# Transfers of 2 MB instead of 1 MB in a context-block kernel that streams 16 samples through on-chip memory

### What is the reference?

```
n, c, h, w = x.shape                       # 16, 256, 128, 128
xf = x.reshape(n, c, h * w)
logits = jnp.einsum('ncs,c->ns', xf, w1) + b1
attn = jax.nn.softmax(logits, axis=-1)
pooled = jnp.einsum('ncs,ns->nc', xf, attn)
ctx = jnp.einsum('oc,nc->no', w2, pooled) + b2
return x + ctx[:, :, None, None]
```

### Which lines change?

A transfer of x or of the output now takes a group of two chunks: 2 MB with rows of 8 KB, in 12 slots of 2 MB; the compute still goes by chunks of 1024. A store waits for the context of both chunks, and a load waits for the store one group back instead of two chunks back. The first sample is still loaded in pieces of 1 MB, each with a semaphore of its own, and the first group of the last sample is stored in two halves. The two small transfers of w1 and b1 are issued by ScalarE's queue instead of SyncE's.

```diff
@@ -30,17 +15,20 @@
     HALVES = C // P
     CHUNK = 1024
     CHUNKS = H * W // CHUNK
-    SLOTS = 24
+    GROUP = 2048
+    PER = GROUP // CHUNK
+    GROUPS = H * W // GROUP
+    SLOTS = 12
     BANK = 512
     LOGIT_BUFS = 3
     EXP_BUFS = 2
     ROUND = 3
     WARM_UPS = 12
     DONE = 16
-    LAG = 2
-    TOTAL = SAMPLES * CHUNKS
+    LAG = 1
+    TOTAL = SAMPLES * GROUPS
     LAST = SAMPLES - 1
-    assert (ROUND * CHUNKS) % SLOTS == 0 and (ROUND * CHUNKS) % LOGIT_BUFS == 0
+    assert (ROUND * GROUPS) % SLOTS == 0 and (ROUND * CHUNKS) % LOGIT_BUFS == 0
     assert CHUNKS % EXP_BUFS == 0 and LAST % ROUND == 0
 
     x_v = x.rearrange("n (h p) a b -> p n h (a b)", p=P)
@@ -53,7 +41,7 @@
         def sem(name):
             return ctx.enter_context(nc.semaphore(name))
 
-        xs = sb("xs", [P, SLOTS, HALVES, CHUNK])
+        xs = sb("xs", [P, SLOTS, HALVES, GROUP])
         exps = sb("exps", [P, EXP_BUFS, CHUNK])
         products = sb("products", [P, EXP_BUFS, HALVES, CHUNK])
         w1_cols = sb("w1_cols", [P, HALVES])
...
@@ -135,47 +131,62 @@
                     sp.compute_val(value)
                 return value
 
-            def load(n, r, k, loads_before):
-
-                wait(sp, chunk_loaded[k], loads_before)
-                sp.dma_start(xs[:, slot(r, k)],
-                             x_v[:, bass.ds(n, 1), :, k * CHUNK:(k + 1) * CHUNK]).then_inc(chunk_loaded[k], DONE)
-
-            def stores_and_loads(n, r, first=0, end=CHUNKS):
+            def load(n, r, g, loads_before):
+
+                wait(sp, group_loaded[g], loads_before)
+                sp.dma_start(xs[:, slot(r, g)],
+                             x_v[:, bass.ds(n, 1), :, g * GROUP:(g + 1) * GROUP]).then_inc(group_loaded[g], DONE)
+
+            def early_load(k, lo, hi, landed):
+
+                at = k % PER * CHUNK
+                sp.dma_start(xs[:, slot(0, k // PER), :, at + lo:at + hi],
+                             x_v[:, 0, :, k * CHUNK + lo:k * CHUNK + hi]).then_inc(landed, DONE)
+
+            def stores_and_loads(n, r, first=0, end=GROUPS):
 
                 for m in range(3):
                     work_out((n + m) * (C * H * W) * 4)
                 dma_ends = [work_out((n + m) * DONE) for m in range(3)]
-                added = work_out((n + 1) * HALVES)
-                for k in range(CHUNKS):
-                    sp.wait_ge(chunk_added[k], added)
-                    sp.dma_start(out_v[:, bass.ds(n, 1), :, k * CHUNK:(k + 1) * CHUNK],
-                                 xs[:, slot(r, k)]).then_inc(chunk_stored[k], DONE)
-                    if first <= k < end:
-                        m, q = divmod(k - LAG, CHUNKS)
-                        sp.wait_ge(chunk_stored[q], dma_ends[m + 1])
-                        up, q = divmod(k - LAG + SLOTS, CHUNKS)
-                        load(n + up, (r + up) % ROUND, q, dma_ends[up])
-
-            with nc.allow_non_contiguous_dma(reason="256 weights and 128 times a bias"):
-                sp.dma_start(w1_cols[:, :], w1.rearrange("(h p) -> p h", p=P)).then_inc(w1_loaded, DONE)
-                sp.dma_start(neg_b1[:, :], b1.to_broadcast([P, 1])).then_inc(b1_loaded, DONE)
-
-            sp.dma_start(xs[:, 0, :, 0:BANK], x_v[:, 0, :, 0:BANK]).then_inc(first_bank_loaded, DONE)
-            sp.dma_start(xs[:, 0, :, BANK:CHUNK], x_v[:, 0, :, BANK:CHUNK]).then_inc(chunk_loaded[0], DONE)
-            for c in range(1, SLOTS):
-                if c == SLOTS - 1:
+                added = work_out((n + 1) * HALVES * PER)
+                for g in range(GROUPS):
+                    sp.wait_ge(group_added[g], added)
+                    sp.dma_start(out_v[:, bass.ds(n, 1), :, g * GROUP:(g + 1) * GROUP],
+                                 xs[:, slot(r, g)]).then_inc(group_stored[g], DONE)
+                    if first <= g < end:
+                        m, q = divmod(g - LAG, GROUPS)
+                        sp.wait_ge(group_stored[q], dma_ends[m + 1])
+                        up, q = divmod(g - LAG + SLOTS, GROUPS)
+                        load(n + up, (r + up) % ROUND, q, dma_ends[up - 1])
+
+            early_load(0, 0, BANK, first_bank_loaded)
+            early_load(0, BANK, CHUNK, early_loaded[0])
+            for k in range(1, CHUNKS):
+                early_load(k, 0, CHUNK, early_loaded[k])
+            for g in range(SLOTS - GROUPS):
+                if g == SLOTS - GROUPS - 1:
                     sp.wait_ge(w2_transposed, HALVES * HALVES)
-                load(c // CHUNKS, c // CHUNKS, c % CHUNKS, c // CHUNKS * DONE)
+                load(1, 1, g, 0)
             stores_and_loads(0, 0, first=LAG)
             with sp.Fori(0, LAST // ROUND - 1) as i:
                 for j in range(ROUND):
                     stores_and_loads(i * ROUND + (1 + j), (1 + j) % ROUND)
-            for n in range(LAST - ROUND + 1, SAMPLES):
-
-                stores_and_loads(n, n % ROUND, end=min(CHUNKS, TOTAL - SLOTS + LAG - n * CHUNKS))
-            for k in range(CHUNKS):
-                sp.wait_ge(chunk_stored[k], DONE * SAMPLES)
+            for n in range(LAST - ROUND + 1, LAST):
+
+                stores_and_loads(n, n % ROUND, end=min(GROUPS, TOTAL - SLOTS + LAG - n * GROUPS))
+
+            for k in range(PER):
+                sp.wait_ge(last_added[k], HALVES)
+                sp.dma_start(out_v[:, LAST, :, k * CHUNK:(k + 1) * CHUNK],
+                             xs[:, slot(LAST % ROUND, 0), :, k * CHUNK:(k + 1) * CHUNK]).then_inc(first_stored, DONE)
+            for g in range(1, GROUPS):
+                sp.wait_ge(group_added[g], SAMPLES * HALVES * PER)
+                sp.dma_start(out_v[:, LAST, :, g * GROUP:(g + 1) * GROUP],
+                             xs[:, slot(LAST % ROUND, g)]).then_inc(group_stored[g], DONE)
+            sp.wait_ge(first_stored, DONE * PER)
+            sp.wait_ge(group_stored[0], DONE * LAST)
+            for g in range(1, GROUPS):
+                sp.wait_ge(group_stored[g], DONE * SAMPLES)
 
         @block.gpsimd
         def _(pool):
...
             def chunk_logits(n, r, k):
-                if k > 0 or not isinstance(n, int):
-                    pe.wait_ge(chunk_loaded[k], DONE * (n + 1))
+                if not isinstance(n, int) and k % PER == 0:
+                    pe.wait_ge(group_loaded[k // PER], DONE * n)
                 buf = (r * CHUNKS + k) % LOGIT_BUFS
                 wait(pe, exp_ready, CHUNKS * n + k + 1 - LOGIT_BUFS)
                 for b in range(CHUNK // BANK):
-                    if k == 0 and isinstance(n, int):
-                        pe.wait_ge(first_bank_loaded if b == 0 else chunk_loaded[0], DONE)
+                    if isinstance(n, int):
+                        pe.wait_ge(first_bank_loaded if k + b == 0 else early_loaded[k], DONE)
                     part = slice(b * BANK, (b + 1) * BANK)
                     for h in range(HALVES):
-                        last = nc.tensor.matmul(logits[:, buf, part], neg_w1[:, h, :], xs[:, slot(r, k), h, part],
+                        last = nc.tensor.matmul(logits[:, buf, part], neg_w1[:, h, :], resident(r, k, h, part),
                                                 start=(h == 0), stop=(h == HALVES - 1))
                 last.then_inc(logits_ready, 1)
 
@@ -239,6 +250,9 @@
 
         @block.scalar
         def _(act):
+            with nc.allow_non_contiguous_dma(reason="256 weights and 128 times a bias"):
+                act.dma_start(w1_cols[:, :], w1.rearrange("(h p) -> p h", p=P)).then_inc(w1_loaded, DONE)
+                act.dma_start(neg_b1[:, :], b1.to_broadcast([P, 1])).then_inc(b1_loaded, DONE)
             act.dma_start(w2_rows, w2.rearrange("(h p) c -> p h c", p=P)).then_inc(w2_loaded, DONE)
             with nc.allow_non_contiguous_dma(reason="256 biases"):
                 act.dma_start(b2_cols[:, :], b2.rearrange("(h p) -> p h", p=P)).then_inc(b2_loaded, DONE)
@@ -258,9 +272,10 @@
 
             def add_context(n, r, k, halves=HALVES):
                 act.wait_ge(context_ready, n + 1)
+                added = last_added[k] if halves < HALVES and k < PER else group_added[k // PER]
                 for h in range(halves):
-                    nc.scalar.activation(xs[:, slot(r, k), h, :], xs[:, slot(r, k), h, :], ACT.Identity,
-                                         bias=context[:, r, h:h + 1], scale=1.0).then_inc(chunk_added[k], 1)
+                    nc.scalar.activation(resident(r, k, h), resident(r, k, h), ACT.Identity,
+                                         bias=context[:, r, h:h + 1], scale=1.0).then_inc(added, 1)
 
             def body(n, r):
 
...
@@ -337,8 +352,9 @@
             def add_context(n, r, k):
 
                 dve.wait_ge(context_ready, n + 1)
-                nc.vector.tensor_scalar(xs[:, slot(r, k), 1, :], xs[:, slot(r, k), 1, :], context[:, r, 1:2], None,
-                                        ALU.add).then_inc(chunk_added[k], 1)
+                added = last_added[k] if k < PER else group_added[k // PER]
```

(20 more changed lines are left out.)

### What did one profiled run look like?

The page is one execution under the profiler, slowest core; times in us unless marked ns, Lnnn a source line. Parts: engine busy times, 40 slices in busy tenths (PEclk is TensorE's granted clock), DMA queues, the critical chain, the costliest instruction groups (busy, mean ns, idle before and its releaser), DMA issues.

```text
span 1461.5 us, 9724 instructions
## 1 busy us (share of the span) xinstructions
PE 1046.1 (72%) x2204; PEld 431.4 (30%) x2204; DVE 938.4 (64%) x1701; ACT 829.0 (57%) x1025; POOL 0.7 (0%) x6
## 2 busy tenths in 40 slices
PE   9897778787778767677676677766766677666640
PEld 4343323233323223222232232322323222222220
DVE  6987777776777666565666565666656556555570
ACT  2386757666666646554555465554655555545562
POOL 0000000000000000000000000000000000000000
PEclk9999999999999998998999899999898989999975
DMA  9889999999999999999999999999999999999989
GB/s 358 339 309 420 419 420 420 420 420 420 421 420 420 421 412 345 330 339 341 341 364 366 360 350 348 359 356 359 365 354 333 339 333 338 341 327 335 335 322 394
DMA packets 140551, 537.65 MB, mean 368 GB/s; under 512 B 8912, under 2 KB 9168, under 8 KB 140496
## 3 DMA queue, kind: packets, MB, share of 16 engines
q1 hardware_dynamic: 139952, 536.91, 98.6%
q10 hardware_dynamic: 544, 0.26, 0.1%
HBM read 268.70 MB, written 268.44 MB: 368 GB/s over the span
## 4 chain that ended last, share of the span: by engine, by line
DMA 87%; DVE 5%; SPq 3%; ACT 1%; issue 1%; PE 1%; ACTq 0%; DVEq 0%
DMA out_dram<-xs 85%; DVE products L308 3%; SPq L141 2%; DVE logits L301 2%; DMA xs<-in_x_dram 2%; ACT xs L262 1%; PE logits L208 1%; PE mapped L219 0%; SPq L152 0%; ACTq L49 0%; ACT weights L256 0%; DVE w2T L295 0%; DVE weighted L321 0%; SPq L164 0%; SPq L162 0%
## 5 line engine op out<-in xcount | busy, mean ns | idle before, releaser
L208 PE MATMUL logits<-xs,neg_w 128*128 128x512 f32 x2048 | 1019.9, 649 | 323.5 <-DMA xs<-in_x_dram 290.9
L208 PEld LDWEIGHTS logits<-xs,neg_w 128*128 128x128 f32 x2048 | 405.5, 206 | 924.9 <-issue 783.0
L301 DVE TENSOR_SCALAR_CACHE_REDUCE logits<-logits,neg_b 128x1024 f32<-128x1024 f32 x256 | 330.7, 1292 | 446.0 <-PE logits L208 446.0
L308 DVE SCALAR_TENSOR_TENSOR products<-xs,exps 128x1024 f32<-128x1024 f32 x512 | 604.9, 1221 | 9.1 <-issue 9.1
L250 ACT ACTIVATE exps<-logits,neg_max 128x1024 f32<-128x1024 f32 x256 | 284.7, 1112 | 501.3 <-DVE logits L301 501.3
L262 ACT ACTIVATE xs<-xs,context 128x1024 f32<-128x1024 f32 x496 | 538.9, 1137 | 37.7 <-DVE context L333 37.7
L219 PE MATMUL mapped<-pooled,w2T 128*128 128x1 f32 x128 | 22.6, 298 | 45.4 <-DVE weighted L321 45.4
L250 ACT ACTIVATION_READ_ACCUMULATOR exps<-logits,neg_max 128x1 f32 x256 | 49.3, 193 | 0.0
L308 DVE DVE_READ_ACCUMULATOR products<-xs,exps 128x1 f32 x512 | 42.4, 83 | 0.0
L256 ACT ACTIVATE weights<-neg_max,neg_top 128x16 f32<-128x16 f32 x16 | 4.9, 308 | 63.8 <-DVE neg_top L316 63.8
L219 PEld LDWEIGHTS mapped<-pooled,w2T 128*128 128x128 f32 x128 | 21.8, 257 | 58.1 <-issue 58.1
(11 more groups left out here) (13 smaller groups left out, 4.9 us busy)
## 6 DMA issues: line engine op xcount, KB each, us to landing
out_dram<-xs SPq DMA_DIRECT2D x256, 1024.0 KB, 16.0
xs<-in_x_dram SPq DMA_DIRECT2D x255, 1024.0 KB, 14.5
xs<-in_x_dram SPq DMA_DIRECT2D x2, 512.0 KB, 6.2
xs<-in_L_conv_w_dram ACTq DMA_DIRECT2D x1, 256.0 KB, 3.3
w_cols<-in_L_conv_w_dram SPq DMA_DIRECT2D x1, 1.0 KB, 2.5
neg_b<-in_L_conv_b_dram SPq DMA_DIRECT2D x1, 0.5 KB, 3.1
b_cols<-in_L_conv_b_dram ACTq DMA_DIRECT2D x1, 1.0 KB, 2.9
```

The lines of the kernel that those rows point to most:

```text
L208: last = nc.tensor.matmul(logits[:, buf, part], neg_w1[:, h, :], xs[:, slot(r, k), h, part], start=(h == 0), stop=(h == HALVES - 1))
L301: nc.vector.tensor_scalar(y, y, neg_b1[:, 0:1], None, ALU.add, ALU.min, accum_out=neg_max[:, r, k:k + 1]).then_inc(min_ready, 1)
L308: last = nc.vector.scalar_tensor_tensor(out=products[:, k % EXP_BUFS, h, :], in0=xs[:, slot(r, k), h, :], scalar=1.0, in1=exps[:, k % EXP_ ...
```

### How fast was the old version?

| what | value |
|---|---|
| timed runs | 1446.36, 1476.0 and 1478.7 us; median 1476.0 us |
| profiled execution, first to last instruction (span; no other time is listed for it) | 1461.5 us |
| moved between memory and core | 268.70 MB read, 268.44 MB written; 368 GB/s over the span |
| busy: PE / DVE / ACT | 72% / 64% / 57% |
| chain that ended last: DMA / DVE / SyncE's queue | 87% / 5% / 3% |
| median from issue to landing: 1 MB store / load | 16.0 us / 14.5 us |

### What did the forecast say?

The prediction took the transfers, 537 MB through busy DMA engines, to bound the kernel: 1476 - 54 (slow stretches) + 8 (both ends) - 1 (small weights off SyncE's queue) = 1429 us, forecast as 1430 us, range 1345 to 1505.

### Did it help?

New time over old: 0.906, so faster.

The kernel after takes 1320.39 us (median of 4 runs, 1316.09 to 1321.3) against 1477.35 us before (median of 4, 1446.36 to 1486.99): a ratio of 0.906, with a 95% interval of 0.8987 to 0.9134. The profiled execution took 1320.31 us, and its span is 1318.5 us.

The account below looks back on a forecast made before the run.

Parts of the forecast that it names:

- The slow stretches at an estimated 370 GB/s: From 560 to 1400 us, 291 MB at 350 and 342 GB/s would go at 370: 840 us become 786, 54 less.
- The share of 0.99: DMA share in good and slow stretches alike, read as longer packets from memory contention between 4 KB reads and writes.
- the good stretch: From 110 to 530 us, 176 MB at 420 GB/s; no gain expected there from 8 KB rows.
- About 8 us at both ends: Added time: first 2 MB store waits for a second chunk, about 4 us; last load brings one more VectorE chunk, 4.5 us.
- The other side: Long transfers lock in the slow pattern: good stretch at 346 GB/s, 509 us instead of 420, total 1573; slower had chance 0.2.

### Why was the prediction right in its direction and wrong in its size?

**The outcome and its cause.** 1430 us was forecast (1345 to 1505), 1320.4 us was measured. The main cause is that the change ended a lasting loss of rate in the stream of transfers: from 530 us to the last load it went at 348 GB/s before and at 417 GB/s after, which is about 145 of the 157 us gained. The loss came with the order in which SyncE waits and issues, and longer rows alone do not prevent it. In the kernel before, the first and the last of the 16 DMA engines to land a transfer are 2.7 us apart from 120 us on and 9.7 us from 520 us on, nearly all of it because one engine lands far behind the other 15, and nothing in the program brings them together again. Ahead of each load SyncE lets the queue down to the 4 MB behind the awaited store (a load, a store, a load and a store of 1 MB), which at 420 GB/s are 10 us. As the spread nears that, the rate falls: 409 GB/s at 7.2 us, 383 at 8.7, 341 at 9.7. It does not recover. One edit that adds only a wait shows that the loss can be undone so: the kernel before with one extra wait per sample, for the store one place back, kept the spread at 2.4 to 4.5 us, had no slow stretch, and took 1339.5 us instead of 1469.8. That it is the spread, against what is queued, through which the waits act, is the reading that fits all runs: a spread of 9.2 us cost nothing with 6 MB queued (420 GB/s), one of 8.7 us cost 37 GB/s with 4 MB. It was not isolated by an edit of its own. The kernel after keeps the spread at 3.2 to 6.7 us and has no slow stretch.

**The slow stretches at an estimated 370 GB/s, 54 us less.** This step failed, in size and in reason. No row gave the 370; it stood for some relief in memory by longer rows. The term measured about 145 us instead of 54, so nearly all of the lost rate came back. And longer rows did not bring it by themselves: rows of 8 KB with the old turns (a store and a load alternate every 1 MB) took 1394.7 us and fell to 374 GB/s for 340 us even in the fastest run; rows of 4 KB with turns of 2 MB took 1348.8 us; and with 4 KB rows and nothing changed but the order of issues (two stores, then two loads), the kernel took 1329.6 us.

**The share of 0.99, read as packets that take longer while engines aren't idle, and so as contention in memory.** This is where the argument went off. The share is the time of the packets' records, and a packet that is held up counts as busy: the records of before hold 5681 packets of over 1.5 times 159 ns, with an excess of 133 us per engine in all. The kernel after has 862 and 21 us. That waits in the program alone take this excess away (to 34 us with one extra wait per sample) shows that the rate was lost to the way in which the engines were fed, not to a fixed price of 4 KB pieces. Long packets also came, with medians of the spread under 3 us, in the two runs in which the queue ran short: 4930 with 105 us when each load waited for the store just ahead, and 5310 of 8 KB with 115 us when each load of the kernel after waited two groups back. That speaks for engines short of queued work; what a held-up packet waits for, no record tells.

**"I expect nothing in the good stretch".** Nearly right: 420 became 425 GB/s from 110 to 530 us, and the undisturbed slices 427. Two packets of 4 KB take 318 ns, one of 8 KB 309 ns. With 537.6 MB, 420 against 427 GB/s is 1280 - 1259 = 21 us by estimate.

**About 8 us at both ends.** Right. The first store is issued at 80.4 us instead of 77.1, and the time from the last load's landing to the end went from 57.4 to 61.1 us: 7 us, where 4 + 4.5 were forecast.

**The other side, long transfers that lock the stream into the slow pattern from the start.** It did not happen: with long transfers the spread stayed at 3.2 to 6.7 us, and from 110 us on the rate was 416 to 425 GB/s. A real danger lay elsewhere and was not named: the kernel after with a load that waits two groups back instead of one took 1592.5 us. There each load stands in SyncE's order behind a store that waits for ScalarE, which waits for logits of a load just issued, and the main queue's share of DMA time falls to 87%.

**What the parts are worth.** Two stores and then two loads, in the kernel before, give 1474.5 - 1329.6 = 145 us. The kernel after with its groups cut into transfers of 1 MB with 4 KB rows takes 1348.8 us, 19 us more; about 6 of these are the ends (the first store 3.9 us later, the tail 1.8 us longer), and beside them lie three pauses of some 5 us each in which SyncE issues nothing at the turn of its loop. One transfer of 2 MB with 8 KB rows, without these pauses, then takes 28 us less; row, size of a transfer and pauses were not taken apart.

**What stays open.** Why the spread is held to some 6 us in the kernel after was not isolated. Its stores wait 120 times for ScalarE (548 us in all, against 60 us in 14 waits before), which holds back the engines that lead; this is argued from the waits, not shown. Why one engine falls behind, and whether it is always the same one, is open too, since the records do not name the engine. In the kernel before its larger steps come with packets of the instruction queue q14 (8 KB, 309 ns): four between 298 and 304 us, where the spread went from 3.6 to 5.5 us, and four between 541 and 548 us, where it went from 7.0 to 8.7 us. That these packets hold up one engine was not tested. Nor do two runs with loads issued one store later (1330.9 us, and 1329.6 us with the old wait) show what later loads do, because in both SyncE also paused for some 10 us at three turns of its loop, and the spread fell there from 8.0 to 3.6 us in one, from 5.7 to 0.4 us in the other.

### What carries over to other kernels?

In a stream that is bound by transfers, compare the rate in slices before the busy share: a fall in the middle of the run at a share of 0.99 can be lost time that the order of issues wins back. When a load waits for the landing of a store, it waits for the slowest of 16 engines, and all the work of the others until then must already be queued; look at how far the landings of one transfer lie apart, whether one engine alone is late, and how much is queued behind the awaited store. Try one re-aligning wait per round, or two stores and then two loads, before resizing transfers, but watch that a load does not come to stand behind a store that needs that very load. And look in the trace of each variant for pauses that the edit did not ask for, such as a stop of the issuing engine at the turn of its loop.

### What did the runs show of the hardware?

An added wait made a stream faster: 1469.8 to 1339.5 us with one wait in 16. In the kernel before, the last of the 16 DMA engines to land a transfer came 0.3 us behind the 15th from 120 us on, 6.6 us from 520 us on and 5.8 to 7.8 us after that, while the other 15 kept within 2.2 to 3.9 us. A spread of 9.3 us did no harm with two stores queued behind the last load (421 GB/s), and with a short queue of 2 MB the stream lost 9% of its rate (382 against 420 GB/s) at a spread of only 2.7 us. With code that differed by a few lines, the issuing engine stopped for some 10 us or 5 us at each turn of its program loop, or not at all.
